# Two message-passing layers on one core: bf16 message parts, four slots, and count matrices of all edge groups built in the first layer

### What is the reference?

```python
def reference(x, src, dst, edge_attr_32, eps):
    m = relu(x[src] + edge_attr_32)                       # layer 0
    x = layernorm(x + (1 + eps) * x + segment_sum(m, dst))
    xs = x * rsqrt(clip(out_degree(src), 1))[:, None]     # layer 1
    x = layernorm(x + segment_sum(xs[src], dst) * rsqrt(clip(in_degree(dst), 1))[:, None])
    return x
```

### What does the change do?

Layer 0 now also builds the count matrices of all 125 groups, 20 of each group's 25 tiles, with the indices alone, and stores them in DRAM (`stash`). Layer 1 gathers nothing: it loads each group's 20 tiles of counts, builds the last 5 tiles, and applies `x_parts`. In layer 0 the messages are cut in three bf16 parts, so that the sum by destination is a bf16 matmul (97 rows of output); the sums before the cut are kept in PSUM; the iota that the one-hot comparisons read is in PSUM; there are four slots; and a group's gathers wait until all but ten of the builds before that group's are done. The finishing steps are written out by hand, and `x` stays in SBUF between the layers. 

```diff
-    NG = 3 * J
-    NC = G - NG * JG // J
+    JA = 13
+    AHEAD = 10
+    R = D3 + 1
+    NC = G
+    CC, CS = C // 2, CH * SPAN
+    HB = J // CH - 1
+    BT, LT = HB * CH, CH
+    stash = [nc.dram_tensor(f"stash{k}", ((NC + 1) // 2, P, HB // 2, 2, 2, CC * CS), BF16, kind="Internal").ap() for k in range(2)]
+        iota_ps = pb("iota_ps")[:, 0:P]
...
-                ve.tensor_tensor(hi_hot[:, :, :], tiles_of(iota[:, :], J), last_dim(s_hi[:, :], P), ALU.is_equal).then_inc(s_v, 1)
-                ve.tensor_tensor(dst_hot[:, :, :], tiles_of(iota[:, :], J), last_dim(rel[:, :], W), ALU.is_equal).then_inc(s_v, 1)
-                    ve.tensor_tensor(piece, piece, rows[:, slot, j0:j1, :], ALU.add).then_inc(s_v, 1)
+                        def chunk(g, k, q):
+                            r = q % 2
+                            if not (isinstance(g, int) and g == 0 and q < 2):
+                                ve.wait_ge(z_built, g * BT + (q - 1) * CH)
+                            ve.tensor_tensor(b_hot[:, r, :, :], tiles_of(iota_ps, CH), last_dim(hi_g[:, k, q * CH:(q + 1) * CH], P), ALU.is_equal)
+                            for t in range(CH):
+                                last = ve.tensor_scalar(key_hot[:, r, t, :], key_iota, key_g[:, k, q * CH + t:q * CH + t + 1], None, ALU.is_equal)
+                            last.then_inc(z_chunk, 1)
+                            def add(h):
+                                j0, j1 = HALVES[h]
+                                if h == 0:
+                                    ve.wait_ge(z_rows[prev], loads(slot, u) * (16 * J))
+                                ve.wait_ge(z_copy, g * 2 - 1 + h)
+                                ve.tensor_tensor(half(h), half(h), rows[:, prev, j0:j1, :], ALU.add).then_inc(z_sum, 1)
+                            def left(h):
+                                ve.wait_ge(z_part0, g * 2 - 1 + h)
+                                ve.scalar_tensor_tensor(half(h), half(h), 0.0, part(0, h), ALU.max, ALU.subtract).then_inc(z_left, 1)
+                            def last_part(h):
+                                ve.wait_ge(z_part1, g * 2 - 1 + h)
+                                ve.tensor_tensor(part(2, h), half(h), part(1, h), ALU.subtract).then_inc(z_part2, 1)
...
+                            if sends(g):
+                                ve.tensor_tensor(dst_hot[:, :, :], tiles_of(iota_ps, J), last_dim(rel[:, :], W), ALU.is_equal).then_inc(z_dst, 1)
+                                last_part(1)
...
+                                # sync, layer 0: the finished counts go to DRAM, 10 tiles at a time
+                                for r in range(HB // 2):
+                                    sp.wait_ge(z_counts, g * BT + (2 * r + 2) * CH)
+                                    sp.dma_start(stash[slot % 2][bass.ds(u * 2 + slot // 2, 1), :, r, :, :, :].squeeze(0).rearrange("p h q x -> p (h q x)"),
+                                                 stage[:, r, :, :, :, :].rearrange("p h q c d -> p (h q c d)")).then_inc(z_stash[r], 16)
...
+                        def step(g, slot, u):      # gpsimd, layer 0
+                            if builds(g):
+                                gp.wait_ge(z_in[slot], (u + 1) * IN)
+                                if not isinstance(g, int) or g >= 4:
+                                    gp.wait_ge(z_sum, g * 2 - 6)
+                                if not isinstance(g, int) or g >= 1:
+                                    gp.wait_ge(z_built, g * BT - AHEAD)
+                                gathers(gp, 0, J, x[:, :], rows[:, slot, :, :], src_t[:, slot, :], z_rows[slot])
...
-                    te.wait_ge(s_v, g * VG + (v0 + 6))
-                    for j in range(J):
-                        te.matmul(hist[:, :], hi_hot[:, j, :], lo_hot[:, j, :], start=False, stop=False)
-                            last = te.matmul(agg[:, :], msg[:, j, :], dst_hot[:, j, :], start=(j == 0), stop=(j == J - 1))
+                                for t in range(BT):
+                                    if t % CH == 0:
+                                        te.wait_ge(z_chunk, g * HB + (t // CH + 1))
+                                    if not (isinstance(g, int) and g * BT + t < 2):
+                                        te.wait_ge(z_counts, g * BT + (t - 1))
+                                    for h in range(2):
+                                        last = te.matmul(built[t % 2][:, h, 0:HK], b_hot[:, r, t % CH, :],
+                                                         key_hot[:, r, t % CH, h * HK:(h + 1) * HK], start=True, stop=True)
+                                    last.then_inc(z_built, 1)
+                                for j in range(J):
+                                    last = te.matmul(hist[:, :], hi_hot[:, j, :], lo_hot[:, j, :], start=False, stop=False)
+                                for j in range(J):
+                                    last = te.matmul(agg[:, :], msg[:, j, 0:R], dst_hot[:, j, :], start=(j == 0), stop=(j == J - 1))
...
-                        each(gp, step, NG - 1)    # layer 1: no gathers are left
+                            for h in range(2):    # sync, layer 1
+                                sp.wait_ge(l_half, k * 2 + (h - 3))
+                                load_counts(sp, slot, use, h)
...
+                                if c0 in (0, CC):
+                                    te.wait_ge(l_load[other][c0 // CC], (use + slot) * 16)
+                                for c in range(c0, c1):
+                                    last = te.matmul(applied.rearrange("m (q d) -> m q d", d=CS), x_parts[:, c, :],
+                                                     counts[:, other, c // CC, :, c % CC, :], start=(c == 0), stop=(c == C - 1))
```

More of the change, by code:

```diff
@@ L92, in build @@
         s_pe = sem("s_pe")
-        s_gp = sem("s_gp")
-        s_agg = sem("s_agg")
         s_out = sem("s_out")
+        z_stash = [sem(f"z_stash{r}") for r in range(HB // 2)]
+        l_load = [[sem(f"l_load{k}{h}") for h in range(2)] for k in range(2)]
         class Tally:
@@ L169, in _, with load_counts, turns, builds @@
                 V(ve.tensor_scalar(fold[:, :], iota[0:D3, 0:D], low[0:D3, 0:1], None, ALU.is_equal))
+                V(ve.tensor_scalar(fold_r[0:D3, 0:D], iota[0:D3, 0:D], low[0:D3, 0:1], None, ALU.is_equal))
         n_const = V.n
+        def load_counts(sp, slot, use, h):
+            sp.dma_start(counts[:, slot, h, 0:HB, :, :].rearrange("p (r q) c d -> p r (q c d)", q=2),
+                         stash[slot][bass.ds(use, 1), :, :, h, :, :].squeeze(0).rearrange("p r q x -> p r (q x)")).then_inc(l_load[slot][h], 16)
         def layer_0():
[L176 to L182, removed]
+            fours = (G - 8) // 4
+            def turns(engine, step):
+                for g in range(4):
+                    step(g, g, 0)
+                with engine.Fori(0, fours) as i:
+                    for slot in range(4):
+                        step(i * 4 + (4 + slot), slot, i + 1)
+                for g in range(4 + 4 * fours, G + 2):
+                    step(g, g % 4, g // 4)
+            def builds(g):
+                return not isinstance(g, int) or g < G
+            def sends(g):
+                return not isinstance(g, int) or 1 <= g <= G
+            def adds(g):
+                return not isinstance(g, int) or 2 <= g
+            def loads(slot, u):
+                return u + 1 if slot else u
             with ExitStack() as own:
                 sb, pb = allocators(own)
[L186 to L191, removed]
+                src_t = sb("src_t", [P, 4, J], I32)
+                dst_t = sb("dst_t", [P, 4, J], I32)
+                edge_t = sb("edge_t", [P, 4, J, D])
+                rows = sb("rows", [P, 4, J, D])
+                msg = sb("msg", [P, J, D3 + 2], BF16)
                 rel = sb("rel", [P, J])
@@ L210, in layer_0 @@
                 bad = sb("bad", [NC, 1])
[L211 to L216, removed]
+                base_f = sb("base_f", [1, G])
+                base_all = sb("base_all", [P, G])
+                agg = pb("agg")[0:R, 0:W]
+                sum_ps = pb("sum_ps")[:, 0:JA * D].rearrange("p (j d) -> p j d", d=D)
+                built = [own.enter_context(nc.psum_tensor(f"built{k}", [P, 2, 512], F32)) for k in range(2)]
+                turn = [built[0][:, k, :] for k in range(2)]
+                misc, spread = (built[1][:, k, :] for k in range(2))
+                z_in = [sem(f"z_in{k}") for k in range(4)]
+                z_edge = [sem(f"z_edge{k}") for k in range(4)]
+                z_rows = [sem(f"z_rows{k}") for k in range(4)]
+                z_idx = sem("z_idx")
+                z_hot = sem("z_hot")
+                z_dst = sem("z_dst")
+                z_acc = sem("z_acc")
+                z_keys = sem("z_keys")
+                z_chunk = sem("z_chunk")
+                z_copy = sem("z_copy")
+                z_sum = sem("z_sum")
+                z_part0 = sem("z_part0")
```

(179 more changed lines are left out.)

789 lines of the change are left out of this document (407 added, 382 removed).

### What did one profiled run look like?

One profiled execution on the slowest core, in us unless ns is written; L12 is line 12 of the kernel. 1 busy time (PEld: TensorE's weight loads), 2 busy tenths in 40 slices (PEclk: granted clock), 3 DMA queues, 4 the chain that ended last, 5 costly groups with the idle time before them and its releaser, 6 DMA issues. The chain is left out here.

```text
span 6590.5 us, 68332 instructions
## 1 busy us (share of the span) xinstructions
PE 2735.5 (42%) x22843; PEld 2287.3 (35%) x22843; DVE 2821.0 (43%) x4668; ACT 1586.5 (24%) x2158; POOL 5094.6 (77%) x4335
## 2 busy tenths in 40 slices
PE   2222222222222222222222222222358888888887
PEld 2222222222222222222222222222346666676665
DVE  5232232232232332332332332332367777777776
ACT  0000000000000000000000000000068888888885
POOL 7787787787787787787787787787767777777773
PEclk7555555555555555655655655655679999999998
DMA  1111111111111111111111111111011111111111
GB/s 45 24 21 22 24 21 22 24 21 22 24 21 22 24 21 22 24 21 22 24 21 22 24 21 22 24 21 21 18 38 19 18 19 18 19 19 19 18 18 28
DMA packets 246364, 147.86 MB, mean 22 GB/s; under 512 B 159962, under 2 KB 229163, under 8 KB 245803
## 3 DMA queue, kind: packets, MB, share of 16 engines
q0 software_dynamic: 138400, 80.97, 7.4%
q1 hardware_dynamic: 107940, 66.58, 4.1%
HBM read 141.61 MB, written 5.61 MB: 22 GB/s over the span
## 5 line engine op out<-in xcount | busy, mean ns | idle before, releaser
L133 POOL DMA_INDIRECT rows<-in_x,src_t x3125 | 3801.4, 1216 | 957.6 <-issue 952.1
L380 PE MATMUL agg<-dst_hot,msg 128*33 128x128 f32 x6250 | 939.7, 326 | 2496.5 <-ACT msg L364 2496.5
L380 PEld LDWEIGHTS agg<-dst_hot,msg 128*33 128x33 f32 x6250 | 830.8, 136 | 2598.9 <-ACT msg L364 2523.4
L133 POOL DMA_INDIRECT rows<-table,src x1200 | 1280.9, 1067 | 387.0 <-issue 378.2
L578 ACT ACTIVATE counts<-built 128x686 bf16<-128x686 f32 x1925 | 1451.1, 988 | 266.6 <-PE built L603 260.4
L364 ACT ACTIVATE msg<-edge_t 128x800 f32<-128x800 f32 (+1 forms) x126 | 108.9, 864 | 4608.7 <-DVE edge_t L297 4608.7
L297 DVE TENSOR_TENSOR edge_t<-edge_t,rows 128x800 f32<-128x800 f32 (+1 forms) x126 | 124.5, 988 | 2118.9 <-DMA rows<-in_x,src_t 2118.9
L603 PE MATMUL built<-key_hot,hi_hot 128*128 128x343 bf16 x3850 | 929.1, 325 | 103.5 <-ACT counts L578 56.7
L622 PE MATMUL applied<-counts,x_parts 128*96 128x175 bf16 x7546 | 911.2, 246 | 0.9 <-ACT prod L583 0.9
L622 PEld LDWEIGHTS applied<-counts,x_parts 128*96 128x96 bf16 x7546 | 785.3, 128 | 150.8 <-ACT counts L578 1.0
L376 PE MATMUL hist<-lo_hot,hi_hot 128*128 128x98 bf16 x3125 | 277.8, 283 | 1004.2 <-DVE lo_hot L288 1004.2
(11 more groups left out here) (109 smaller groups left out, 704.4 us busy)
## 6 DMA issues: line engine op xcount, KB each, us to landing
edge_t<-in_edge_attr SPq DMA_DIRECT2D x125, 400.0 KB
rows<-in_x,src_t POOLq DMA_INDIRECT x3125, 2.3
rows<-table,src POOLq DMA_INDIRECT x1200
src_t<-in_src SPq DMA_DIRECT2D x125, 12.5 KB
dst_t<-in_dst SPq DMA_DIRECT2D x125, 12.5 KB
base_t<-in_dst SPq DMA_DIRECT2D x125, 0.5 KB
x<-x SPq DMA_DIRECT2D x1, 1568.0 KB
x<-in_x SPq DMA_DIRECT2D x1, 1372.0 KB
```

What stands on the lines that cost most here:

```text
L133: gp.indirect_dma_start(rows_d[:, j, :], None, nodes, bass.IndirectOffsetOnAxis(ap=src_d[:, j:j + 1].bitcast(U32), axis=0),).then_inc(s, 16)
L380: last = te.matmul(agg[:, :], msg[:, j, :], dst_hot[:, j, :], start=(j == 0), stop=(j == J - 1))
```

### How long did it take before?

| what | value |
|---|---|
| time, median of three | 6592.14 us |
| profiled execution, its time / its span | 6592.27 us / 6590.5 us |
| first gather of layer 0 issued | at 9.93 us |
| last sum of layer 0 (L300) starts | at 4767.10 us |
| layer 1's first build (L519) starts, last sum (L559) starts | at 4824.57 us, 6543.91 us |
| GpSimd busy | 5094.6 us (77%) |
| VectorE, ScalarE, TensorE matmuls busy | 2821.0, 1586.5, 2735.5 us |
| moved by DMA | 147.86 MB, 22 GB/s over the span |

### What was expected?

Gathers were to bound layer 0 (125 x 31.4 + 120 = 4045 us), TensorE and count loads together layer 1 (12.2 x 125 = 1525); with finishing 95 the sum is 5665, predicted as 5670 us, range 5500 to 5950.

### Faster or slower?

Run time went down by 16.6%.

The changed kernel takes 5495.88 us (median of 8 runs, 5492.96 to 5502.08), against 6588.27 us beside it on the same chip: ratio 0.8342, 95% interval 0.8333 to 0.8351. The profiled execution has a span of 5501.9 us.

What follows compares the result with a forecast made beforehand.

Steps and rivals of the forecast that it cites:

- Layer 0 set by gathers, stretched by VectorE: Layer 0: gathers set the pace, stretched beside VectorE comparisons of two SBUF tensors; 37.5 us a group falls to about 31.4.
- The prediction's premise: Layer 0: a gather beside a VectorE instruction reading PSUM stays at 0.94 us, against 3.09 beside two SBUF tensors.
- The new work hides under the gathers: Layer 0, each group: VectorE about 26 us and ScalarE about 18 us, both under the gathers' 31 us.
- Longer preparation, 120 us on top of the groups: Layer 0: 120 us added to 125 x 31.4; longer preparation for all 125 groups delays builds by about 90 us.
- The gathers' hold until a group's builds are nearly done: Layer 0: making gathers wait for builds should cost nothing.
- Layer 1 at 12.2 us a group: Layer 1: TensorE's 11 us and count loads' 11.7 us taken together as 12.2 us, times 125 groups, 1525 us.
- The term for TensorE: Layer 1, each group: 98 applying matmuls 8.2 us, five builds about 1.6, folding 1.1; 11 us in all.
- the price of the loads: Layer 1: each group's 3.51 MB of counts loads at 301 GB/s, taking 11.7 us.
- the half microsecond a group: Layer 1: the group taken as 12.2 us, above the 11.7 us of count loads, with TensorE at 11 us.
- The finishing stages, 95 us: After each layer's sums: the two finishing stages stay near 95 us together.

### Why was the prediction right in direction and 174 us too high?

The main cause of the gain is where one operand of VectorE's comparisons lies. Layer 0 before was a chain of 3125 gathers on GpSimd, 0.94 us each and 0.30 us between them, but the one that started inside each large comparison of two SBUF tensors took 2.3 to 4.1 us. With the iota of these comparisons in PSUM, and nothing else of the change, the kernel took 5828.87 us instead of 6589.31: 760 of the 1092 us. With the iota alone put back in SBUF the changed kernel took 6312.16 us instead of 5495.88. The remaining 332 us are layer 1, 339 us shorter, less the 7 us by which the finishing stages grew.

- **Layer 0 set by gathers, stretched by VectorE: right.** Forecast 31.4 us a group once freed; measured 31.5, from the second group's first gather at 78.4 us to the last at 3987.1. The prediction's premise that an operand in PSUM frees the gather was drawn from a gather of 0.94 us beside a sum that reads PSUM. That line could not show it: this gather had started 0.66 us before the sum, and a gather that has started is not held by a comparison of two SBUF tensors either, as two lines of the kernel before show:

```profile
2003.18 0.95 POOL L133 DMA_INDIRECT rows<-in_x,src_t  x1 [0.30 <-issue]
2003.23 3.48 DVE L286 TENSOR_TENSOR hi_hot<-iota,s_hi 128x3200 bf16<-128x3200 f32 x1
```

The premise was right, and what shows it is the kernel with the iota alone moved.

The Trainium skill, SBUF — State Buffer, section "Who interferes with whom", says that a VectorE instruction with two SBUF inputs contends with a GpSimd instruction that reads SBUF, and that one with at most one SBUF input, outside the 2-port modes, doesn't. The traces agree: 3.10 us with the iota in SBUF, 0.94 us with it in PSUM, beside the same 3.48 us comparison. In the same section the page infers that writing descriptors is not stalled by such an instruction. The traces do not contradict it: the gather that started at 2004.44 us is held until the comparison ends at 2006.71, but then runs its last 0.82 us beside the next comparison, which starts at 2006.63; which part of a gather is held is not shown.

- **The new work hides under the gathers: right.** In 1000 us of layer 0 VectorE is busy 749 us (23.6 us a group; forecast 26) and ScalarE 597 us (18.8; forecast 18), TensorE 538 us, and VectorE waits 5.26 us for rows in the group that was read. With 140 GB/s of stores and loads beside them the gathers took 956 ns in the mean.
- **Longer preparation, 120 us on top of the groups: too much.** Layer 0 ended at 4011 us, not 4045. 125 groups of 31.5 us leave some 70 us on top; the groups were 16 us longer than forecast and the rest 50 us shorter, 34 us in all. Of the 120 us the prediction explained 90, as the delay of the builds. The gathers do not wait for the whole preparation, only 38.2 us once.
- **The gathers' hold until a group's builds are nearly done "should cost nothing": wrong, small.** Without it the kernel took 5469.83 us, 26 us less. It costs at the start, a wait of 38.2 us before the second group; the other 116 waits are 0.3 us each, no longer than the usual gap between two gathers.
- **Layer 1 at 12.2 us a group: the step that failed.** The sum had 11 us for TensorE and 11.7 us for the loads of counts at 301 GB/s, and took 12.2 "together", as if the two got in each other's way. Layer 1 measured 1380.5 us, 11.0 a group (10.8 in the steady stretch), 145 us less than the 1525. The term for TensorE was right, and it alone was the answer: without the loads layer 1 took 1367.1 us, so they add 0.1 us a group. With 48 of the 98 applying matmuls left out it stopped at 1069.9 us, where the loads ran at 416 GB/s, so their own limit is 8.4 us a group, not 11.7. Of the 145 us, 82 come from the price of the loads and 63 from the half microsecond a group that was added on top of it. The price was taken from 2 us of loads of `x`. The DMA share was 1.02 there, as if nothing more could be had, yet the trace of the kernel before had another 2 us with that share, stores of `x_parts`, at 425 GB/s (the last columns are granted clock, DMA share, GB/s):

```profile
4806.00:4808.00 2.00, 0.00 (x0) 0.00 (x0) 2.00 (x2) 0.95 (x1) 0.00 (x0) 0.50 1.02 425
```

- **The finishing stages, 95 us: 15 us too little.** The first grew from 57 to 73 us, which the prediction did not look at: the turning of sums is now 196 matmuls on 97 rows, 47.9 us busy, with a round (448 columns of `x`) every 6.7 us; before it was 98 on 33 rows, 11.8 us busy, with a round every 1.66 us. The granted clock was 0.50 and 0.52.

The three sizes give 34 + 145 - 15 = 164 us; the rest is the rounding of 5665 to 5670 and the 6 us between the profiled execution and the median.

Where layer 1's 339 us came from was not in the prediction at all. Its 1200 gathers ran back to back for 1662 of 1720 us. With TensorE's and ScalarE's work on 20 of 25 builds cut to almost nothing in the kernel before, the gathers took 1804 us and the kernel 6721 us instead of 6592: less work on TensorE and ScalarE alone is worth nothing there, in the one run made. The gathers, which set the pace before, are gone after the change, and TensorE, 94% busy at a granted clock of 0.99, is what is left. That moving the builds into layer 0 is what makes this affordable is argued from the busy times (ScalarE was 85% busy in layer 1 before, with builds for 77 groups and not 125), not shown by a run of its own: no run leaves out the gathers and keeps the builds in layer 1.

### What carries over to other kernels?

Where GpSimd's gathers set the pace, look at each gather's duration, not their mean: a few that are three times longer name the VectorE instruction beside them, and moving one operand of it to PSUM can be worth more than any saved work. Look for a gather that starts inside the instruction: one that started before it tells nothing. When two costs overlap, try the larger one before adding anything to it. Price a transfer by a stretch with the same kind and size of transfer; a DMA share near 1 is not enough, since it stood at 1.02 here at 301 GB/s, at 1.02 at 425 and at 1.01 at 416. When an engine looks 86% busy, ask which queue never pauses before calling it the limit.

### What did the runs show of the hardware?

- In layer 0 of the kernel before, each of the 375 gathers that started inside a large VectorE comparison of two SBUF tensors ended 0.81 to 0.83 us after that comparison did, and so took 2.3 to 4.1 us; one that started inside the add of rows (0.99 us) ended 0.81 us after it and took 1.73 us. With one operand in PSUM the gather took 0.94 us. The comparison itself took 3.48 us either way: only GpSimd paid.
- Two SBUF inputs are not the only case. A gather that started inside a `tensor_scalar` of 3200 elements of 4 bytes, with one SBUF input, that was followed at once by another such instruction, took 3.66 us and ended 0.11 us after the second; one inside a `tensor_reduce` of 3.48 us took 0.94 us.
- `key_hot`, a one-input comparison of SBUF data at 0.33 to 0.41 us for 686 elements of 2 bytes, hardly touched the gathers of the changed kernel: none of the 3125 took more than 1.11 us. With comparisons of two SBUF tensors between such keys and no pause, one gather took 6.33 us.
- Loads of 1.76 MB, kept in the queue ahead of need, ran at 416 GB/s over 800 us. The Trainium skill, DMA: Bandwidth & Descriptors, section "Bandwidth", gives 341 GB/s for one transfer of 1 MB and 425 for 16 MB, issued from GpSimd. The sustained rate here, issued from SyncE, is near the second.
- The granted clock of TensorE was 0.61 on average in 1000 us of layer 0, with 54% of the time busy, and 1.00 in 800 us of layer 1, with 95% busy; in the kernel before, 0.59 with 26% and 0.94 with 86%.
